# Silu on ScalarE in place of Tanh, the smoothing rows exchanged between VectorE and GpSimd, and the last up product scaled on VectorE

## The edit

ScalarE's Tanh of half the gate becomes Silu of the gate. GpSimd multiplies the Silu's output, instead of the gate, by the up scale, which is no longer halved. VectorE's joining operation is gone for batches 0 to 2; for batch 3 VectorE multiplies the up product by the up scale in `scale_up` and then by the Silu, and GpSimd has no product. VectorE smooths the gate row and GpSimd the up row. The new tuples with no member leave their branches unused. The order of steps of all engines is new; of the tail the core of it is shown.

```diff
-project.167-175 turn3.2 project.176-191 turn_u.0 turn_g.0 scores1.2 gate.0 turn_probs1.2 turn3.3 pv1.2 scores1.3 up.0
-turn_u.1 turn_probs1.3 turn_g.1 pv1.3 gate.1 turn_inter.0 down.0 up.1 turn_g.2 turn_u.2 gate.2 up.2 turn_g.3 turn_u.3
+turn_probs1.1 turn3.2 project.161-164 pv1.1 project.165-181 turn3.3 project.182-191 turn_u.0 turn_g.0 scores1.2 gate.0
+turn_probs1.2 scores1.3 pv1.2 turn_probs1.3 up.0 turn_g.1 pv1.3 gate.1 turn_u.1 turn_inter.0 down.0 up.1 turn_g.2
...
-turn_probs1.1 weights.21 pv1.1 weights.22 scales.0 weights.23 halve.0 codes.1 scales.1 scores1.2 turn_probs1.2 gate.0
-pv1.2 scores1.3 halve.1 silu.0 turn_probs1.3 scale_i.0 pv1.3 codes.2 gate.1 scales.2 down.0 codes.3 scales.3 gate.2
-silu.1-2 scale_i.1 gate.3 scale_i.2 silu.3 down.1 scale_i.3 down.2-3
+pv1.1 codes.0 weights.22 scales.0 weights.23 codes.1 scales.1 scores1.2 gate_down.0 turn_probs1.2 gate.0 scores1.3
+pv1.2 turn_probs1.3 silu.0 pv1.3 scale_i.0 gate.1 codes.2 scales.2 down.0 codes.3 scales.3 gate.2 silu.1-2 scale_i.1
+gate.3 scale_i.2 scale_up.3 silu.3 down.1 scale_i.3 down.2-3
...
-turn_g.0 scale_g.1 scores1.2 turn_probs1.2 turn3.3 gate.0 scale_u.1 mean4.2 scores1.3 turn_probs1.3 norm4.2 turn_u.1
-turn_g.1 scale_i.0 mean4.3 turn_inter.0 norm4.3 scale_g.2 scale_u.2 turn_g.2 turn_u.2 gate.1 scale_g.3 gate.2
+turn_u.0 turn_g.0 scale_g.1 scores1.2 scale_u.1 turn_probs1.2 scores1.3 gate.0 turn_probs1.3 mean4.2 turn_g.1 norm4.2
+mean4.3 scale_i.0 gate.1 turn_inter.0 norm4.3 turn_u.1 scale_g.2 scale_u.2 turn_g.2 turn_u.2 scale_g.3 gate.2
...
+LEAN_GATE = (3,)
...
             def scale_gate(b):
-                pool.wait_ge(gate_done.sem, gate_done.at(b))
-                pool.wait_ge(swu_halved, 1)
-                nc.gpsimd.tensor_tensor(gate_s[b], gate[b], swu_bc, ALU.mult).then_inc(gate_scaled.sem, 1)
+                pool.wait_ge(silu_done.sem, silu_done.at(b))
+                if b == 0:
+                    pool.wait_ge(row_loaded[3], 16)
+                nc.gpsimd.tensor_tensor(gate_s[b], silu_out[b], swu_bc, ALU.mult).then_inc(gate_scaled.sem, 1)
...
-            def tanh_gate(b):
+            def silu_gate(b):
                 act.wait_ge(gate_done.sem, gate_done.at(b))
-                nc.scalar.activation(half_tanh[b], gate[b], ACT.Tanh, scale=0.5).then_inc(tanh_done.sem, 1)
+                nc.scalar.activation(silu_out[b], gate[b], ACT.Silu).then_inc(silu_done.sem, 1)
...
             def codes(b):
                 v.wait_ge(xb_ready.sem, xb_ready.at(b))
                 if b == 0:
-                    v.wait_ge(row_loaded[1], 16)
-                nc.vector.tensor_tensor(codes_u[b], xb[b], iu_bc, ALU.mult).then_inc(xs_u_done.sem, 1)
+                    v.wait_ge(row_loaded[0], 16)
+                nc.vector.tensor_tensor(codes_g[b], xb[b], ig_bc, ALU.mult).then_inc(xs_g_done.sem, 1)
...
             def silu(b):
 
-                v.wait_ge(tanh_done.sem, tanh_done.at(b))
-                v.wait_ge(gate_scaled.sem, gate_scaled.at(b))
-                link(nc.vector.scalar_tensor_tensor(half_tanh[b], half_tanh[b], 1.0, gate_s[b], ALU.add, ALU.mult))
+                if b in LEAN_GATE:
+                    v.wait_ge(up_scaled, LEAN_GATE.index(b) + 1)
+                    v.wait_ge(silu_done.sem, silu_done.at(b))
+                    link(nc.vector.tensor_tensor(gate[b], silu_out[b], gate_s[b], ALU.mult))
+                else:
+                    v.wait_ge(gate_scaled.sem, gate_scaled.at(POOL_GATES.index(b)))
+                    v.wait_ge(up_mm.sem, up_mm.at(b))
+                    link(nc.vector.scalar_tensor_tensor(gate[b], ffn_bank[b][1], scale_u[b], gate_s[b], ALU.mult, ALU.mult))
...
+            def scale_up(b):
                 v.wait_ge(up_mm.sem, up_mm.at(b))
-                link(nc.vector.scalar_tensor_tensor(gate[b], ffn_bank[b][1], scale_u[b], half_tanh[b], ALU.mult, ALU.mult))
-                nc.vector.tensor_scalar(inter[b], gate[b], SWIGLU_LIMIT, -SWIGLU_LIMIT, ALU.min, ALU.max).then_inc(inter_done.sem, 1)
+                if LEAN_GATE.index(b) == 0:
+                    v.wait_ge(row_loaded[3], 16)
+                nc.vector.scalar_tensor_tensor(gate_s[b], ffn_bank[b][1], scale_u[b], swu_bc, ALU.mult, ALU.mult).then_inc(up_scaled, 1)
```

More of the change, by code:

```diff
@@ L27 @@
 project.0-1 project.8-9 warm.0 project.2 project.10 project.3 warm.1 project.11 project.4-7 project.12-15 turn1.0
[L28 to L34, removed]
-project.167-175 turn3.2 project.176-191 turn_u.0 turn_g.0 scores1.2 gate.0 turn_probs1.2 turn3.3 pv1.2 scores1.3 up.0
-turn_u.1 turn_probs1.3 turn_g.1 pv1.3 gate.1 turn_inter.0 down.0 up.1 turn_g.2 turn_u.2 gate.2 up.2 turn_g.3 turn_u.3
-gate.3 up.3 turn_inter.1 down.1 turn_inter.2 down.2 turn_inter.3 down.3
+scores0.0 project.16-19 turn_probs0.0 project.20-23 pv0.0 turn1.1 project.24-25 scores0.1 project.26-28 turn2.0
+project.29-32 turn_probs0.1 project.33 low.0 project.34-39 turn_low.0 project.40-41 pv0.1 lora.0 project.42-51 turn1.2
+turn2.1 project.52 low.1 scores0.2 project.53-54 turn_low.1 project.55-57 turn_probs0.2 project.58-59 lora.1
+project.60-64 turn1.3 project.65-69 pv0.2 project.70-74 scores0.3 project.75-78 turn2.2 project.79-82 low.2
+project.83-84 turn_probs0.3 project.85-89 turn_low.2 project.90-95 lora.2 project.96-103 pv0.3 project.104-117 turn2.3
+project.118-119 low.3 project.120-128 turn_low.3 project.129-130 turn3.0 project.131-135 scores1.0 project.136-141
+lora.3 turn_probs1.0 project.142-143 turn3.1 project.144-148 pv1.0 project.149-154 scores1.1 project.155-160
+turn_probs1.1 turn3.2 project.161-164 pv1.1 project.165-181 turn3.3 project.182-191 turn_u.0 turn_g.0 scores1.2 gate.0
+turn_probs1.2 scores1.3 pv1.2 turn_probs1.3 up.0 turn_g.1 pv1.3 gate.1 turn_u.1 turn_inter.0 down.0 up.1 turn_g.2
+turn_u.2 gate.2 up.2 turn_g.3 turn_u.3 gate.3 up.3 turn_inter.1 down.1 turn_inter.2 down.2 turn_inter.3 down.3
 """,
@@ L40 @@
 ctxT.0 first.0 ctxT.1 first.2 first.1 ctxT.2-3 first.3 ctxT.4-7 stats1.0 norm1.0 weights.2 bias.0 project.7 scores0.0
[L41 to L46, removed]
-turn_probs1.1 weights.21 pv1.1 weights.22 scales.0 weights.23 halve.0 codes.1 scales.1 scores1.2 turn_probs1.2 gate.0
-pv1.2 scores1.3 halve.1 silu.0 turn_probs1.3 scale_i.0 pv1.3 codes.2 gate.1 scales.2 down.0 codes.3 scales.3 gate.2
-silu.1-2 scale_i.1 gate.3 scale_i.2 silu.3 down.1 scale_i.3 down.2-3
+stats1.1 project.15 small.0 turn_probs0.0 weights.3 norm1.1 pv0.0 stats1.2 norm2.0 weights.4 project.23 scores0.1
+turn_probs0.1 split_up.0 low.0 weights.5 project.31 route.0 turn_low.0 weights.6 norm1.2 lora.0 pv0.1 project.39
+stats1.3 norm2.1 project.47 low.1 route.1 norm1.3 weights.7 scores0.2 turn_probs0.2 turn_low.1 project.55 weights.8
+lora.1 weights.9 project.63 pv0.2 scores0.3 norm2.2 weights.10 low.2 weights.11 route.2 turn_low.2 turn_probs0.3
+weights.12 norm3.0 weights.13 lora.2 pv0.3 weights.14 norm2.3 norm3.1 weights.15-16 low.3 route.3 turn_low.3
+weights.17-18 scores1.0 lora.3 turn_probs1.0 weights.19 norm3.2-3 pv1.0 weights.20 scores1.1 turn_probs1.1 weights.21
+pv1.1 codes.0 weights.22 scales.0 weights.23 codes.1 scales.1 scores1.2 gate_down.0 turn_probs1.2 gate.0 scores1.3
+pv1.2 turn_probs1.3 silu.0 pv1.3 scale_i.0 gate.1 codes.2 scales.2 down.0 codes.3 scales.3 gate.2 silu.1-2 scale_i.1
+gate.3 scale_i.2 scale_up.3 silu.3 down.1 scale_i.3 down.2-3
 """,
@@ L62 @@
-turn_g.1 scale_i.0 mean4.3 turn_inter.0 norm4.3 scale_g.2 scale_u.2 turn_g.2 turn_u.2 gate.1 scale_g.3 gate.2
+small.0 turn_probs0.0 weights.3 turn1.1 mean2.0 project.23 weights.4 scores0.1 ctx.1 turn2.0 split_up.0 turn_probs0.1
+project.31 weights.5 ctx.2 low.0 turn_low.0 project.39 weights.6 mean3.0 mean2.1 project.47 turn2.1 ctx.3 turn1.2
+low.1 weights.7 scores0.2 weights.8 turn_low.1 turn_probs0.2 project.55 project.63 weights.9 mean3.1 turn1.3 mean2.2
+weights.10 project.71 turn2.2 weights.11 project.79 scores0.3 low.2 weights.12 project.87 turn_low.2 turn_probs0.3
@@ new lines @@
+weights.13 project.95 project.103 weights.14 mean3.2 mean2.3 weights.15 turn2.3 weights.16 project.111 project.119
+low.3 project.127 turn_low.3 weights.17 turn3.0 weights.18 scores1.0 turn_probs1.0 project.135 weights.19 mean3.3
+project.143 turn3.1 weights.20 scores1.1 project.151 mean4.0 turn_probs1.1 weights.21 norm4.0 project.159 turn3.2
+weights.22 project.167 mean4.1 project.175 weights.23 norm4.1 scale_g.0 scale_u.0 turn3.3 project.183 project.191
+turn_u.0 turn_g.0 scale_g.1 scores1.2 scale_u.1 turn_probs1.2 scores1.3 gate.0 turn_probs1.3 mean4.2 turn_g.1 norm4.2
@@ L65 @@
     "gpsimd": """
-var1.0 ctx.0 var1.1 var2.0 var1.2 ctx.1 var2.1 var1.3 ctx.2-3 load_ffn.1 var3.0-1 var2.2 var3.2 var2.3 load_ffn.0
-load_ffn.2 var3.3 var4.0 codes.0 var4.1 codes.1 gate.0 var4.2 silu.0 codes.2 var4.3 gate.1 codes.3 down.0 gate.2
-silu.1-2 gate.3 silu.3 down.1-2
+var1.0 ctx.0 var1.1 var2.0 var1.2 ctx.1 var2.1 var1.3 ctx.2 var2.2 var3.0-1 ctx.3 var2.3 load_ffn.1 var3.2-3 var4.0
```

(95 more changed lines are left out.)

## The computation

```python
def _dynamic_quant(x, inv_smooth):
    xs = x.astype(jnp.float32) * inv_smooth
    scale = jnp.maximum(jnp.max(jnp.abs(xs), axis=-1, keepdims=True) / QMAX, 1e-08)
    q = jnp.clip(jnp.round(xs / scale), -QMAX, QMAX)
    return (q, scale)
...
x_flat = x.reshape(-1, H).astype(jnp.bfloat16)
qg, sg = _dynamic_quant(x_flat, inv_gate)
qu, su = _dynamic_quant(x_flat, inv_up)
gate_out = _quant_gemm(qg, sg, w_gate, s_wgate)
up_out = _quant_gemm(qu, su, w_up, s_wup)
inter = jax.nn.silu(gate_out) * up_out
inter = jnp.clip(inter, -SWIGLU_LIMIT, SWIGLU_LIMIT).astype(jnp.bfloat16)
qi, si = _dynamic_quant(inter, inv_inter)
out = _quant_gemm(qi, si, w_down, s_wdown)
```

## Baseline

| what | value |
| --- | --- |
| median of 3 runs | 195.84 us |
| lowest and highest | 195.35 and 220.15 us |
| the profiled execution | 194.77 us |
| its span on the slowest core, 5 | 192.8 us |
| spans of the eight cores | 190.5 to 192.8 us |
| TensorE, VectorE, ScalarE, GpSimd busy | 177.8, 131.3, 110.8, 54.5 us |

### Its profile

How to read it: one execution, slowest core, us unless ns; L and a number is a source line. 1 busy time by engine, 2 the same in 40 slices (tenths; PEclk the granted TensorE clock), 3 DMA queues, 4 the chain that set the end, 5 groups by cost and what they waited for, 6 DMA issues and landing times.

```text
span 192.8 us, 3057 instructions; the slowest of 8 cores (190.5 to 192.8 us)
## 1 busy us (share of the span) xinstructions
PE 177.8 (92%) x1172; PEld 150.0 (78%) x1172; DVE 131.3 (68%) x224; ACT 110.8 (57%) x194; POOL 54.5 (28%) x65
## 2 busy tenths in 40 slices
PE   7499999999999999999999999999999987887780
PEld 7378788898889878999999999999999763444330
DVE  0369567767784684764656545549999478999864
ACT  4265471575358419615366556466598869777530
POOL 2000160114007813000015000114060236978490
PEclk9969999999999999999999999999999999999998
DMA  6898999761630069256698697999000000020025
GB/s 91 210 316 280 279 277 312 289 247 14 262 111 0 3 123 202 92 121 208 236 141 222 98 204 161 250 249 309 9 2 2 3 0 0 2 109 3 0 112 214
DMA packets 12590, 27.76 MB, mean 144 GB/s; under 512 B 1696, under 2 KB 4768, under 8 KB 12576
## 3 DMA queue, kind: packets, MB, share of 16 engines
q1 hardware_dynamic: 9968, 24.43, 41.6%
q0 software_dynamic: 2608, 3.15, 11.0%
HBM read 28.62 MB, written 2.10 MB: 159 GB/s over the span
## 4 chain that ended last, share of the span: by engine, by line
PE 79%; DVE 11%; DMA 4%; ACT 3%; issue 1%; POOL 1%; SPq 0%; DVEq 0%
PE kg L652 15%; PE kg L658 15%; PE kg L655 15%; PE single L717 4%; PE single L684 4%; PE double L800 4%; DMA w_raw<-in_w_chunks_dram 4%; PE double L664 3%; PE double L758 3%; DVE sm L992 3%; DVE kT_room L1000 2%; PE double L696 2%; PE single L664 2%; PE double L698 2%; PE double L697 2%; PE double L826 2%
## 5 line engine op out<-in xcount | busy, mean ns | idle before, releaser
L652 PE MATMUL kg<-kT_parts,w_parts 128*128 128x256 f32 x128 | 37.2, 291 | 0.0
L658 PE MATMUL kg<-kT_parts,w_parts 128*128 128x256 f32 x128 | 36.2, 283 | 0.0
L655 PE MATMUL kg<-kT_parts,w_parts 128*128 128x256 f32 x128 | 36.2, 283 | 0.0
L854 DVE TENSOR_TENSOR w_parts<-w_raw,w_parts 128x1024 fp32r<-128x1024 f32 x22 | 28.2, 1281 | 11.4 <-ACT w_parts L490 11.3
L652 PE MATMUL kg<-ctxT_parts,w_parts 128*128 128x512 f32 x64 | 27.0, 423 | 2.8 <-ACT w_parts L468 2.8
L658 PE MATMUL kg<-ctxT_parts,w_parts 128*128 128x512 f32 x64 | 25.7, 401 | 0.0
L655 PE MATMUL kg<-ctxT_parts,w_parts 128*128 128x512 f32 x64 | 25.6, 400 | 0.0
L490 ACT ACTIVATE w_parts<-w_raw 128x1024 fp32r<-128x1024 f32 x22 | 23.2, 1053 | 4.1 <-PE kg L658 3.9
L401 POOL TENSOR_SCALAR var_eps<-sq_sum 128x1 f32<-128x1 f32 x12 | 2.8, 237 | 79.2 <-ACT deviations L552 79.1
L655 PEld LDWEIGHTS kg<-kT_parts,w_parts 128*128 128x128 f32 x128 | 24.5, 191 | 0.2
L652 PEld LDWEIGHTS kg<-kT_parts,w_parts 128*128 128x128 f32 x128 | 24.5, 191 | 0.2
(11 more groups left out here) (195 smaller groups left out, 373.4 us busy)
## 6 DMA issues: line engine op xcount, KB each, us to landing
w_raw<-in_w_chunks_dram SPq DMA_DIRECT2D x22, 512.0 KB, 6.8
ctxT_raw<-in_ctx_T_dram SPq DMA_DIRECT2D x8, 256.0 KB, 8.3
xs<-in_x_dram SPq DMA_DIRECT2D x4, 512.0 KB, 14.0
ctx_raw<-in_ctx_dram SPq DMA_DIRECT2D x4, 512.0 KB, 8.1
out_dram<-xs SPq DMA_DIRECT2D x8, 256.0 KB, 2.1
w_raw<-in_w_chunks_dram SPq DMA_DIRECT2D x4, 256.0 KB, 8.0
ctx_raw<-in_w_gate_T_dram POOLq DMA_DIRECT2D x1, 1024.0 KB, 11.6
wuT<-in_w_up_T_dram POOLq DMA_DIRECT2D x1, 1024.0 KB, 21.1
```

The costliest lines, as they stand in the source:

```text
L652: nc.tensor.matmul(bank, w_hi[:, i % 2, k, :], of_hi, start=(k == 0), stop=False)
L655: nc.tensor.matmul(bank, w_hi[:, i % 2, k, :], of_lo, start=False, stop=False)
L658: ins = nc.tensor.matmul(bank, w_lo[:, i % 2, k, :], of_hi, start=False, stop=(k == KD - 1))
L854: nc.vector.tensor_tensor(w_lo[:, i % 2, :, :].rearrange("p k m -> p (k m)"), w_raw[:, i % RAW, :], w_hi[:, i % 2, :, :].rearrange("p k m ...
```

## On the chip

Run time went up by 3.8%.

The changed kernel took 203.95 us (median of 4 runs, 201.28 to 204.66); the kernel before took 195.59 us in its 4 runs. The ratio is 1.0378, with a 95% interval of 1.0314 to 1.0443: slower, and outside the range that was forecast. In two of the changed kernel's four runs one die of cores ran behind the other at a lower clock; the ratios leave such runs out, so they do not follow exactly from the medians. Each experiment's ratio is to runs of the kernel before on the same occasion, in which it took 194.1 to 194.4 us.

The account below looks back on a forecast made before the run. VectorE's maxima were taken to bound about 160 to 172 us, then the chain through ScalarE and TensorE to the end. The sum was 195.84 - 0.8 - 0.2 = 194.8 us, range 192.6 to 197.0 us.

Parts of the forecast that it names:

- The earlier reordering only fills TensorE, which is already full, and I count nothing for it.: Ahead of the tail: the new order of steps was taken to fill only an already full TensorE, and counted as nothing.
- That 0.8 us would come forward ahead of VectorE's maxima: In the tail, ahead of VectorE's bounding maxima: what is left of at most 2.3 us after about 1.5 us is given back.
- up to 2.3 us: Most that could come forward in the tail: batch 0's product 0.68, down-row scaling 0.74, VectorE's wait for GpSimd 0.84 us.
- gave back 1.5 us: In the tail: Silu's table load and GpSimd's product behind the Silu start batch 2's normalisation later, costing about 1.5 us.
- The wait for GpSimd ahead of batch 0's maximum: VectorE's 0.84 us wait before 159.94 us, which it may lose through the new order of scores, Silu and softmax.
- The table load: Ahead of batch 0's gate on ScalarE: Silu should need a table load, which took 1.28 us.
- The last batches: Savings of batches 1 to 3 lie beside TensorE's chain of turns and down products, so bring about 0.2 us.
- The strongest way to the other side: In the tail: table load and serial Silu and GpSimd product delay batch 2's row beyond what is freed; 197.3 us.
- VectorE's full stretch: From about 160 to 172 us VectorE sets the pace through its maxima; in the adverse case it starts 1.5 us later.

## Review

### Why the prediction was wrong

**Main cause.** The changed kernel loses most of its time while the projections still run, not in the tail, the stage from the last projection product to the end, that the forecast was about. On its slowest core the last projection product starts 7.3 us later than on the slowest core of the kernel before, and only 1.2 us more are lost behind it. SyncE loads two broadcast rows of 512 KB each ahead of weight chunk 12. Chunk 12, issued at 83.64 us on the slowest core, landed 11.27 us later. TensorE, which had been full in this stage, waited 3.57 us and then ran at a granted clock of 0.50, its lower level, for about 5 us; a wait of 2.0 us behind chunk 18 followed. With chunk 12's load alone put ahead of the two rows the kernel took 198.41 us, a ratio of 1.018 to the kernel before instead of 1.038; with SyncE's whole earlier order from chunk 9 on it took 197.04 us, a ratio of 1.014. That is 2.4 of the 3.8 points, or per cent of the time of the kernel before.

**The step that failed: "The earlier reordering only fills TensorE, which is already full, and I count nothing for it."** The prediction put the new order of steps ahead of the tail, the loads among them, at nothing. A full TensorE has nothing to win from an order, but it can lose: the new load order was worth 2.4 points. What counted was the bytes ahead of the chunk. With the rows behind it, TensorE was busy from 92 to 97 us on all eight cores, even when the chunk's load waited for the same scores as the rows had (198.69 us). The Trainium skill, page "DMA: Bandwidth & Descriptors", section "Queues, rings and completion order", says that each DMA engine takes the descriptors of a ring in their order. By that rule, 1 MB of rows goes out first, and the trace agrees.

**It needs both halves of the reordering.** The new load order in the kernel before cost only 0.5%: 195.84 us, against 194.42 us on the same occasion. There chunk 12's split, ScalarE's first work on it, began at 93.7 us at the latest. In the changed kernel it began at 96.1 us on a core that had issued the load at 83.72 us, 12.3 us before. Which of the new computing orders stretches the landing was not found, nor whether it is one of them. That ScalarE copies the low-rank row for TensorE only behind the chunk's split does not make it dear: with the two exchanged the kernel still took 202.15 us. GpSimd's weight loads are not the cause either: at their earlier places the kernel took 204.68 us.

**That 0.8 us would come forward ahead of VectorE's maxima: none did.** The prediction let up to 2.3 us come forward and gave back 1.5 us. The wait for GpSimd ahead of batch 0's maximum did shrink, from 0.84 to 0.26 us:

```profile
167.65 0.69 DVE L1008 TENSOR_REDUCE sm<-kT_room 128x1 f32<-128x512 f32 x1 [0.26 <-POOL kT_room L457]
...
171.25 2.29 DVE L1008 TENSOR_REDUCE sm<-kT_room 128x2 f32<-128x2048 f32 x1
```

But counted from the start of the last projection product, batch 0's maximum starts 0.4 us later than before (14.22 us against 13.85 us), and batch 2's starts at 17.8 us in both kernels. Then 1.4 us are lost before the last maximum, to a meeting with GpSimd. GpSimd's product for batch 3 now runs while VectorE scales batch 2's two maxima, and this operation on 128x2 numbers took 2.03 us instead of 0.17 to 0.23 us. With the earlier load order and, on top of it, a wait that keeps the two apart it took 0.17 us again, the tail went from 47.9 us or more to between 46.9 and 47.3 us, and the ratio from 1.014 to 1.0095. VectorE ended with GpSimd, at 175.60 and 175.57 us. The Trainium skill, page "SBUF — State Buffer", section "Who interferes with whom", names the mechanism: the two engines share one pair of ports, whoever starts first keeps it for its whole instruction, and a `tensor_scalar` can be of the kind that needs it. By that rule VectorE would end with GpSimd, and the trace agrees.

**The table load: right in kind, and inside the 1.5 us given back.** It took 1.28 us and stood on the chain. With Tanh for Silu besides, and so no second table, the kernel took 195.55 us, 0.5 to 0.6 us less than with it, by intervals that overlap; on the four cores of one die the tail fell from between 46.9 and 47.3 us to 46.6 or 46.7 us, so more than half of the load is hidden. The Silu began 0.01 us behind the load, and the load 0.02 us behind the softmax's last instruction. The Trainium skill, page "ScalarE: Activation LUTs", section "What ACT_TABLE_LOAD costs", gives 1283 ns for the load and a drain of about 1380 ns beside it. The trace has the 1283 ns, but no drain shows here, and the measurement stands.

**The last batches: borne out as far as the trace goes.** The last wait of VectorE for a down product is 1.20 us (1.37 us before), so what VectorE no longer does in the later batches lies beside TensorE's chain. The 0.2 us counted for it was not measured by itself. Of the whole gain of 1.0 us that was forecast for the tail about 0.1 us is there once the meeting and the second table are gone; as changed, the tail is 1.1 us longer.

**The strongest way to the other side was looked for in the wrong stage.** It had the table and the serial Silu delay batch 2's row, VectorE's full stretch start 1.5 us later, and the kernel take 197.3 us. Batch 2's maximum does not start later, as said above. With SyncE's order back the kernel took 197.04 us, but that it comes so near is luck: the tail's part is 1.1 us and comes mainly from the meeting with GpSimd, and the rest lies ahead of the tail.

**What stays open.** With the load order put back, the meeting avoided and no second table, 0.6 points, 1.3 us, are still lost, ahead of the tail. With the first two alone, the slowest core (193.6 us) had TensorE idle for 1.8 us more than the other cores between 20 and 60 us, and the five cores with no such loss there or behind chunk 18 ended at 190.7 to 191.9 us, no later than the 190.5 to 192.8 us of the kernel before. By this profile the remainder is in waits of TensorE on single cores. In the changed kernel itself one core that ended at 200.2 us had lost most of its time in the same early stretch, where its TensorE was idle for 3.9 us. Why the new orders bring more such waits was not tested.

### What to carry to other kernels

When a change rewrites orders, read the order of the load queue first: for each load, what stands ahead of it, how many bytes, and how soon its reader needs it. Look hardest at the stage in which TensorE is full: here a wait of 3.57 us was followed by about 5 us at the lower clock, so it cost nearer 6 us, by an estimate that adds half of the 5 us. Before work is moved between VectorE and GpSimd, look at which of their instructions will now run at the same time. And where cores end far apart, measure each stage on each core: here the tail was equal on all eight, and that alone says that the loss lies ahead of it.

### What the runs showed of the hardware

- Behind a wait of 3.57 us TensorE's granted clock was 0.50 in the next 5 us, and 18 matmuls, some of them twice as wide, were issued where a core without the wait issued 38. Core 6 and core 3, in one execution of one program, ended 8.9 us apart, although both took 47.9 us from their last projection product to the end.
- A VectorE operation on 128x2 numbers took 2.03 us instead of 0.17 us beside a GpSimd product, and ended with it; the same operation on 128x1, at 168.37 us within another GpSimd product (167.91 us, 2.14 us long), took 0.15 us.
- One chunk of 512 KB took 7.5 us to land on core 3 and 12.3 us on core 1, with the same rows ahead of it in the same execution.
